# Statistics moved into the expert layers, and the recurrence's biases, pushes and unread products re-placed

**Trace summary.** The page is one execution under the profiler, slowest core; times in us unless marked ns, Lnnn a source line. Parts: engine busy times, 40 slices in busy tenths (PEclk is TensorE's granted clock), DMA queues, the critical chain, the costliest instruction groups (busy, mean ns, idle before and its releaser), DMA issues. The chain is left out here.

```text
span 3584.4 us, 62057 instructions
## 1 busy us (share of the span) xinstructions
PE 2626.0 (73%) x17302; PEld 2229.8 (62%) x17302; DVE 2003.3 (56%) x7125; ACT 1419.6 (40%) x4085; POOL 886.3 (25%) x884
## 2 busy tenths in 40 slices
PE   1853999166488489999999649992551498958877
PEld 1753999155488477777777549992441375537767
DVE  3675355334626857777767743543447796236633
ACT  1531777111187343333223116662662264224433
POOL 0115754300153300000000067554332132022100
PEclk9975999667599779999999759996775699978899
DMA  5121444200434122223232214431110122000034
GB/s 191 53 76 62 134 122 116 71 0 0 112 99 123 48 88 83 95 100 111 102 113 72 58 57 121 108 104 53 41 35 2 39 94 92 0 15 0 0 109 129
DMA packets 243796, 271.35 MB, mean 76 GB/s; under 512 B 41828, under 2 KB 193892, under 8 KB 243556
## 3 DMA queue, kind: packets, MB, share of 16 engines
q1 hardware_dynamic: 221796, 222.27, 19.7%
q0 software_dynamic: 21760, 46.18, 4.2%
HBM read 183.42 MB, written 81.27 MB: 74 GB/s over the span
## 5 line engine op out<-in xcount | busy, mean ns | idle before, releaser
L1469 PE MATMUL _scan_ps_reset_candidate<-x,ident 128*128 128x256 f32 x1024 | 358.1, 434 | 0.0
L648 ACT ACTIVATE top_hidden<-top_ps_up,top_b_up 128x128 f32<-128x128 f32 x960 | 274.8, 369 | 103.4 <-PE top_ps_up L577 96.8
L577 PE MATMUL top_ps_up<-top_rows_t,top_w_up_here 128*128 128x128 f32 x1920 | 259.4, 279 | 0.3
L504 POOL IOTA top_expert_number_int<- 128x8 int32 x2 | 0.3, 138 | 1045.1 <-POOLq L84 1045.1
L585 PE MATMUL top_ps_out<-top_w_down,top_hidden 128*128 x1920 | 254.4, 276 | 1.0 <-DVE top_out L784 1.0
L526 POOL DMA_INDIRECT top_rows_back<-sorted_out,top_slot x192 | 188.9, 984 | 218.5 <-DMA sorted_out<-top_out 136.9
L577 PEld LDWEIGHTS top_ps_up<-top_rows_t,top_w_up_here 128*128 128x128 f32 x1920 | 238.2, 195 | 1.9 <-ACT top_rows_t L631 1.1
L585 PEld LDWEIGHTS top_ps_out<-top_w_down,top_hidden 128*128 128x128 f32 x1920 | 234.5, 193 | 1.5 <-issue 1.5
L784 DVE TENSOR_TENSOR top_out<-top_ps_out,top_b_down 128x128 f32<-128x128 f32 x240 | 69.4, 289 | 242.9 <-PE top_ps_out L585 242.9
L1574 ACT ACTIVATE recur_scan_reset<-_scan_ps_reset_candidate,recur_scan_bias 128x32 f32<-128x32 f32 x256 | 73.6, 288 | 322.4 <-PE _scan_ps_reset_candidate L1469 322.4
L577 PE MATMUL glu_ps_up<-glu_rows_t,glu_w_up_here 128*128 128x128 f32 x1408 | 190.4, 279 | 4.3 <-DVE glu_hidden L774 3.6
(11 more groups left out here) (465 smaller groups left out, 6828.1 us busy)
## 6 DMA issues: line engine op xcount, KB each, us to landing
recur_adj_adj<-adj_band_scaled SPq DMA_DIRECT2D x32, 896.0 KB, 4.5
slice_weights<-make_sw SPq DMA_DIRECT2D x32, 512.0 KB, 2.6
spread_sw<-slice_weights SPq DMA_DIRECT2D x32, 512.0 KB, 3.6
recur_scan_push_adj<-in_push_adj SPq DMA_DIRECT2D x62, 256.0 KB
top_rows<-sorted_in SPq DMA_DIRECT2D x120, 128.0 KB
sorted_out<-top_out SPq DMA_DIRECT2D x120, 128.0 KB
recur_adj_adj<-in_far_adj SPq DMA_DIRECT2D x28, 512.0 KB, 3.9
sorted_in<-table_zeros SPq DMA_DIRECT2D x20, 576.0 KB
```

The source lines that it names most:

```text
L577: last = nc.tensor.matmul(ps_u[n % 2][:, c * P:(c + 1) * P], w_here[n % 2][:, c * P:(c + 1) * P], g_t[n % 2][:], start=True, stop=True)
L648: last = nc.scalar.activation(hid[n % 3][:, c * P:(c + 1) * P], ps_u[n % 2][:, c * P:(c + 1) * P], ACT.Relu, bias=bu[:, bass.ds(expert[n] ...
L1469: return nc.tensor.matmul(out, lhs, rhs, start=start, stop=stop, skip_group_check=True)
```

**Timings so far.**

| What | us |
|---|---|
| Median of 3 runs (lowest to highest) | 3584.59 (3574.09 to 3592.02) |
| The profiled execution's own time / its span in the profile | 3586.57 / 3584.4 |
| Busy time: TensorE, VectorE, ScalarE | 2626.0, 2003.3, 1419.6 |
| Recurrence, from 1292 to 2006 of the span: stretch / TensorE busy in it | 714.00 / 711.18 |
| The same stretch: VectorE busy / ScalarE busy | 506.26 / 214.48 |
| Granted clock of TensorE from 1291 to 1300 / 1300 to 1400 / behind that | 0.50 / 0.83 / 1.00 |
| Two reset products that follow one another at the 0.50 clock | 1294.05, 1297.29 |
| Ahead of the third expert layer: first bn_stats / first normalised tile | 2022.73 / 2044.47 |
| Behind it: last bn_stats, at / first normalised tile of the next layer | 2476.52 / 2486.79 |

**Task.**

```python
def _layernorm(x, axis=-1, eps=1e-05):
    m = jnp.mean(x, axis=axis, keepdims=True)
    v = jnp.var(x, axis=axis, keepdims=True)
    return (x - m) / jnp.sqrt(v + eps)
...
def _L2_gnn_ref(h_e, adj, W_ioux, b_ioux, W_iouh, b_iouh, W_coux, b_coux, W_couh, b_couh):
    ...
    norm_adjT = jnp.swapaxes(adj, 1, 2) * dinv[:, :, None]
    def step(h, i):
        x = jnp.take(h_e, i, axis=1)
        row = jnp.take(norm_adjT, i, axis=1)
        x_par = jnp.einsum('bj,bjd->bd', row, h)
        iou = x @ W_ioux.T + b_ioux + x_par @ W_iouh.T + b_iouh
        r, z = jnp.split(iou, 2, axis=1)
        r, z = (jax.nn.sigmoid(r), jax.nn.sigmoid(z))
        hc = jnp.tanh(x @ W_coux.T + b_coux + x_par * r @ W_couh.T + b_couh)
        h_new = z * x_par + (1.0 - z) * hc
        h = jax.lax.dynamic_update_slice(h, h_new[:, None, :], (0, i, 0))
        return (h, None)
    h_out, _ = jax.lax.scan(step, h_e, jnp.arange(n))
    return h_out
...
    x = x + _L0_gnn_ref(_layernorm(x, axis=-1), adj, ...)
    x = x + _L0_ffn_ref(_layernorm(x, axis=-1), ...)
    x = x + _L1_gnn_ref(_layernorm(x, axis=-1), adj, ...)
    x = x + _L1_ffn_ref(_layernorm(x, axis=-1), ...)
    x = x + _L2_gnn_ref(_layernorm(x, axis=-1), adj, ...)
    x = x + _L2_ffn_ref(_layernorm(x, axis=-1), ...)
    x = x + _L3_gnn_ref(_layernorm(x, axis=-1), adj, ...)
    x = x + _L3_ffn_ref(_layernorm(x, axis=-1), ...)
```

**Change tried.** Six of the statistics stages are taken out. Their work moves into the expert layers: moments are taken part by part ahead of the normalisation, with ScalarE's square root between ScalarE's other work, and the statistics for the following layer at the layer's end. The late adjacency load is cut into 16 pieces, two with each load of rows. In the recurrence the biases no longer stand in the activations: the normalised inputs get plus 1, and the input weights get the summed bias less their column sum, divided by 128 (the normalised inputs themselves sum to zero). The transposes and near pushes come behind the candidate product, both halves of a long push stand side by side at u = 3, the unread products are shortened by what useful products stand beside them, and 16 unread products run ahead of the first node.

```diff
--- before
+++ after
+LATE_PIECES = 16
...
                             sp.wait_ge(sent[p], 16 * top * PARTS[p])
-                            if late and p + 1 == len(PARTS):
-                                late(sp)
                     if m >= 2:
                         sp.wait_ge(g_t_ps, 2 * m - 2)
                     sp.dma_start(g[m % 2][:], core.sorted_in[2 * m * P:(2 * m + 2) * P, :].rearrange("(t p) d -> p t d", p=P)).then_inc(g_loaded[m % 2], 16)
+                    piece = 2 * (m - Q0[-1] // 2)
+                    if late and 0 <= piece < LATE_PIECES:
+                        late(sp, piece)
+                        late(sp, piece + 1)
...
-                for n in range(FIRST_GROUP[2]):
+                def root_of(k, a, b):
+                    act.wait_ge(variance, k + 1)
+                    nc.scalar.activation(root[:, a:b], root[:, a:b], ACT.Sqrt).then_inc(rooted, 1)
+                root_of(0, 0, STARTS[1])
+                for n in range(4):
+                    keep_y_t(n)
+                root_of(1, STARTS[1], STARTS[2])
+                for n in range(4, FIRST_GROUP[2]):
                     keep_y_t(n)
                 exp_of(0)
+                root_of(2, STARTS[2], TILES)
                 for n in range(FIRST_GROUP[2], GROUPS_ROUTED):
                     keep_y_t(n)
                 exp_of(1)
...
+                root_of(3, 0, TILES)
...
+                def variance_of(a, b):
+                    mean, even, odd = core.mean[:, a:b], core.parts[:, a:b, 0:3], core.parts[:, a:b, 3:6]
+                    mine.step(v.tensor_tensor(mean, even[:, :, 1], odd[:, :, 1], ALU.add))
+                    mine.step(v.tensor_scalar(mean, mean, 0.5, None, ALU.mult))
+                    mine.mark(v.tensor_tensor(root[:, a:b], even[:, :, 2], odd[:, :, 2], ALU.add))
+                    mine.step(v.tensor_tensor(half_gap[:, a:b], mean, odd[:, :, 1], ALU.subtract))
+                    mine.step(v.tensor_tensor(half_gap[:, a:b], half_gap[:, a:b], half_gap[:, a:b], ALU.mult))
+                    mine.step(v.scalar_tensor_tensor(root[:, a:b], root[:, a:b], 1.0 / D, half_gap[:, a:b], ALU.mult, ALU.add))
+                    v.tensor_scalar(root[:, a:b], root[:, a:b], LN_EPS, None, ALU.add).then_inc(variance, 1)
+                def inverse_root(k, a, b):
+                    dve.wait_ge(rooted, k + 1)
+                    mine.step(v.reciprocal(core.rstd[:, a:b], root[:, a:b]))
+                def moments(p):
+                    a, b = STARTS[p], STARTS[p] + PARTS[p]
+                    for t in range(a, b):
+                        last = v.bn_stats(core.parts[:, t, :], core.x[:, t, :])
+                    last.then_inc(parts_done, 1)
+                    dve.wait_ge(parts_done, p + 1)
+                    variance_of(a, b)
                 def normalise(p):
+                    inverse_root(p, STARTS[p], STARTS[p] + PARTS[p])
...
+                moments(0)
                 normalise(0)
+                moments(1)
                 normalise(1)
                 dve.wait_ge(gate_loaded, 32)
                 choose(0)
                 assign(0)
+                moments(2)
...
+                v.engine_nop().then_inc(parts_done, 1)
+                dve.wait_ge(parts_done, 4)
+                variance_of(0, TILES)
+                inverse_root(3, 0, TILES)
...
-    def load(sp, j):
-        for i in range(HALVES):
-            sp.dma_start(quarters[j][i][:], adj[:, j * P:(j + 1) * P, i * P:(i + 1) * P].rearrange("b p n -> p b n")).then_inc(loaded, 16)
+    EACH = LATE_PIECES // HALVES
+    BATCH = B // EACH
+    def load_late(sp, piece):
+        i, b = piece // EACH, piece % EACH * BATCH
+        sp.dma_start(quarters[1][i][:, b:b + BATCH, :], adj[b:b + BATCH, P:2 * P, i * P:(i + 1) * P].rearrange("b p n -> p b n")).then_inc(loaded, 16)
     with st.block() as block:
         @block.sync
         def _(sp):
-            load(sp, 0)
-    return quarters, loaded, lambda sp: load(sp, 1)
+            for i in range(HALVES):
+                sp.dma_start(quarters[0][i][:], adj[:, 0:P, i * P:(i + 1) * P].rearrange("b p n -> p b n")).then_inc(loaded, 16)
+    return quarters, loaded, load_late
...
-                    nc.scalar.activation(y_t[:, n // LANES, :, n % LANES], ps_y[s][:, 0:N], ACT.Copy).then_inc(y_t_kept, 1)
+                    nc.scalar.activation(y_t[:, n // LANES, :, n % LANES], ps_y[s][:, 0:N], ACT.Copy, bias=1.0).then_inc(y_t_kept, 1)
...
+WARM_UP = 8
...
-                with nc.allow_non_contiguous_dma("six columns of bias"):
-                    sp.dma_start(bias[:, 0, 0:2], col(b_ioux, 2)).then_inc(loaded, 16)
-                    sp.dma_start(bias[:, 1, 0:2], col(b_iouh, 2)).then_inc(loaded, 16)
-                    sp.dma_start(bias[:, 0, 2:3], col(b_coux, 1)).then_inc(loaded, 16)
-                    sp.dma_start(bias[:, 1, 2:3], col(b_couh, 1)).then_inc(loaded, 16)
+                for k, (gates, cand_bias) in enumerate(((b_ioux, b_coux), (b_iouh, b_couh))):
+                    sp.dma_start(bias[:, k, 0:2 * P], row(gates, 2 * P)).then_inc(loaded, 16)
+                    sp.dma_start(bias[:, k, 2 * P:3 * P], row(cand_bias, P)).then_inc(loaded, 16)
...
-                def fill(g, first=False):
-                    mm(idle_rc[(g + 1) % 2], core.ident[:], core.x[:, 0:2, :], start=first)
+                def fill(g, tiles=2, first=False):
+                    if tiles > 0:
+                        mm(idle_rc[(g + 1) % 2][:, 0:tiles * P], core.ident[:], core.x[:, 0:tiles, :], start=first)
+                for k in range(WARM_UP):
+                    fill(0, first=k == 0)
                 pe.wait_ge(loaded, 128)
+                mm(ps_tr[:, 0:3 * P], core.ones[:], wx[:].rearrange("p g f -> p (g f)"), start=True, stop=True).then_inc(wx_columns, 1)
+                for k in range(WARM_UP):
+                    fill(0)
+                pe.wait_ge(wx_ready, 1)
...
                     mm(part[:, 0, :, u, :], wh[:, 0, :], sums).then_inc(r_ps, 1)
                     mm(ps_z[:, :, u, :], wh[:, 1, :], sums).then_inc(z_ps, 1)
+                    for ks, quad in far_steps[t, 0]:
+                        far_quad(ks, k + 1, quad, ks == k)
+                    fill(g, 2 - len(far_steps[t, 0]))
+                    pe.wait_ge(xr_ready, t + 1)
+                    mm(part[:, 1, :, u, :], wh[:, 2, :], xr[:]).then_inc(cand_ps, 1)
+                    useful = len(far_steps[t, 1])
                     if u == 0 and s >= 0:
                         transpose_rows(s)
-                    for ks, quad in far_steps[t, 0]:
-                        far_quad(ks, k + 1, quad, ks == k)
-                    fill(g, t == 0)
-                    pe.wait_ge(xr_ready, t + 1)
-                    mm(part[:, 1, :, u, :], wh[:, 2, :], xr[:]).then_inc(cand_ps, 1)
-                    fill(g)
+                        useful += 1
+                    if u == 3 and s in PUSHING_FAR and len(pushed_targets(s)) > 4:
+                        useful += 2
+                    fill(g, 2 - useful)
+                    if u == 1 and s in PUSHING:
+                        push_near(s)
                     if u == 3 and first_taken <= g + 1 < GROUPS_ALL:
                         pe.wait_ge(arrived_taken, g)
+                    if u == 3 and s in PUSHING_FAR:
+                        push_rows(s, 0, True)
+                        push_rows(s, 1, True).then_inc(pushed_rest, 1)
                     for ks, quad in far_steps[t, 1]:
                         far_quad(ks, k + 1, quad, ks == k)
-                    if u == 0 and s - 1 in PUSHING_FAR:
-                        push_rows(s - 1, 1, True).then_inc(pushed_rest, 1)
-                    if u == 1 and s in PUSHING:
-                        push_near(s)
                     if u == 2 and g + 1 < GROUPS_ALL:
                         own_part(g + 1, 0)
                         own_part(g + 1, 2)
-                    if u == 3 and s in PUSHING_FAR:
-                        push_rows(s, 0, True)
                     if u == 3 and g + 1 < GROUPS_ALL:
                         pe.wait_ge(z_ready, t + 1)
                         own_part(g + 1, 1)
...
-                    a(r[:], part[:, 0, :, u, :], ACT.Sigmoid, bias=bias[:, 0, 0:1]).then_inc(r_ready, 1)
+                    a(r[:], part[:, 0, :, u, :], ACT.Sigmoid).then_inc(r_ready, 1)
                     act.wait_ge(z_ps, t + 1)
-                    a(z[t % 2][:], ps_z[:, :, u, :], ACT.Sigmoid, bias=bias[:, 0, 1:2]).then_inc(z_ready, 1)
+                    a(z[t % 2][:], ps_z[:, :, u, :], ACT.Sigmoid).then_inc(z_ready, 1)
                     act.wait_ge(cand_ps, t + 1)
-                    a(cand[:], part[:, 1, :, u, :], ACT.Tanh, bias=bias[:, 0, 2:3]).then_inc(cand_ready, 1)
+                    a(cand[:], part[:, 1, :, u, :], ACT.Tanh).then_inc(cand_ready, 1)
...
-                v.tensor_tensor(bias[:, 0, :], bias[:, 0, :], bias[:, 1, :], ALU.add).then_inc(b_ready, 1)
                 mine = Own(dve, own, 0, 0)
```

(25 more changed lines are left out.)

**Effect.** The edit saved 3.9% of the run time.

The changed kernel takes 3444.41 us as the median of four runs (3440.49 to 3445.81), against 3579.34 us for the kernel before beside it (3573.14 to 3592.02). The ratio is 0.961, with a 95% interval of 0.9579 to 0.9642: 135 us less. The forecast was 3450 us, within 3400 to 3510.

The account below looks back on a forecast made before the run. The recurrence's chain of dependent nodes was taken as delayed by side work ahead of ready products in TensorE's queue. Recurrence 102, late load 10 and statistics 23 us sum to 135 us, giving 3450 us, within 3400 to 3510.

Parts of the forecast that it names:

- The step on the queue: Recurrence, TensorE's queue: side work ahead of ready products delays the chain; the new order takes most of 0.37 us per node.
- whether the halves of a push overlap: Recurrence, long push at u = 3: 0.91 us for 384 columns, more if the two halves don't overlap; gives some gain back.
- The step on the activations: Recurrence: without a per-row operand, the two activations on the chain each lose up to 0.09 us.
- The sum for a node: Recurrence: up to 0.5 us per node, taken as 0.40 after some is given back; about 102 us over 256 nodes.
- The step on the 16 warm-up products: Ahead of the recurrence's first node: the 16 unread products roughly pay for themselves.
- The load of the adjacency's second half, in pieces: Outside the recurrence: the late load held TensorE's rows back up to 14.0 us; pieces should save about 10.
- The statistics: Three expert layers: about 7 us gained ahead and 2 behind each, 27, less ScalarE's function changes, say 23 us.
- The stages outside the recurrence: Late load in pieces and statistics in the expert layers: 10 and 23 us, together 33 us gained.
- The rival, a clock that falls with fewer unread products: Recurrence: shorter unread products and 64-row pushes drop the clock to 0.50, 115 us more, 3667 us; chance of slower 0.03.

**Why the prediction was right in its sum, and where its steps were off.**

**The main cause.** The gain is the recurrence's: it fell from 713.0 to 604.2 us for 256 nodes, 108.8 of the 141.7 us between the two traces. Most of that is the order of TensorE's queue. With the old order put back into the changed kernel the time rose by 69.5 us, to 3513.91 us, the recurrence by 73.9, and a node that begins a group of four (u = 0) took 3.40 us, as before the change. Of the order, 38.8 us are the unread products that are shortened where useful ones stand (with full ones the kernel took 3483.17 us), and 18.4 us are the two halves of a long push that run side by side (with the halves apart it took 3462.8 us). The activations without a per-row operand hold some 30 us beside the new order: with the operand back the kernel took 3476.26 us.

**The step on the queue: right.** The forecast read, from a queue that was busy for 711 of 714 us and from the timeline of one group, that side work stood ahead of products that were ready, and that most of 0.37 us for a node could be had. The old order put back cost 0.29 us for a node (73.9 / 256). The forecast weighed whether the halves of a push overlap and left that open; they do: 384 columns for both halves took 0.92 us, for one 0.91. In the whole recurrence the pushes of 384 columns were busy for 12.7 us before and for 6.4 after, each pass at 535 ns in both (groups by form, first before, then after):

```profile
L1469 PE MATMUL recur_scan_ps_sums<-recur_scan_push_adj,recur_scan_rows 64*128 64x384 f32 x28 | 12.7, 535 | 0.0
```

```profile
L1522 PE MATMUL recur_scan_ps_sums<-recur_scan_push_adj,recur_scan_rows 64*128 64x384 f32 x28 | 6.4, 535 | 0.0
```

The Trainium skill, TensorEngine Tiling (Array Packing), section Key Properties, says that different tiles of the array can run products in parallel; this trace agrees, as both halves of 64 rows end 0.01 us later than one alone.

**The step on the activations: right in kind, smaller where the queue decides.** The forecast took the 90 ns from another stage, where the same copy took 365 ns with a per-row operand (there a scale) and 275 without. In the recurrence the activations went from 288 to 198 ns, the same 90. The Trainium skill, ScalarE: Activation LUTs, section What ACT_TABLE_LOAD costs, gives 93 ns for such an operand; this trace agrees with its 90. Two of them in 256 nodes would be 46 us. With the operand put back the recurrence took 37.5 us more, but about 7 of these are a fall of the granted clock to 0.50 over five nodes; some 30 are the operand's, as the tanh hides in the nodes in which TensorE's own queue is last. Beside the old order the shorter activations are worth less: behind the first 14 nodes the kernel before was 18.6 us slower than the changed kernel with the old order, and only the activations differ there.

**The sum for a node: 0.40 us forecast, 0.42 measured** (108.8 / 256), and the agreement is in part luck. Of the 108.8 us, 73.9 are the order, and about 20 the activations beside the old order. The remaining 15 are a slow start that is gone, and the forecast had no term for it: before, the first 11 nodes ran at a granted clock of 0.50 and took 43.2 us, where they took 26.8 in the changed kernel with the old order, at 1.00. Without that the gain is 0.37 us for a node. Order and activations overlap by about 10 us: alone they were worth 73.9 and some 30, together some 94.

**The step on the 16 warm-up products: right for them, but the price of the start and what it gave were missed.** They were said to pay roughly for themselves, and without them the kernel took 3443.66 us against 3444.41. But the start of the recurrence grew by 7.8 us, mostly for another reason, which the forecast didn't price: without these products 16.0 us still passed from the first weight load to the first sigmoid, against 9.5 before. In that time the biases now arrive as broadcast rows, a product sums the weights' columns and VectorE changes the weights. The 15 us of the slow start more than offset that, and they are not the warm-up's alone: without it the changed kernel had only four nodes at the clock of 0.50, and its recurrence took 3.9 us more.

**The load of the adjacency's second half, in pieces: 10 us forecast, 11.5 measured** with the two large transfers put back. TensorE's longest wait for rows in that layer was 14.0 us before, 0.5 after and 13.4 with the large transfers back.

**The statistics: mis-sized.** The forecast took 7 us for the front of each expert layer and 2 behind it, less something for ScalarE's changes of function, 23 in all. The first row was sent 12.8, 11.2 and 13.6 us earlier in the three layers, 37.6 in all, and behind them little came (0.8 us behind the third, nothing behind the first). The term left out a wait that the trace before shows: VectorE normalised all of two parts, and then stood idle until the first part's logits came from TensorE, for 4.48, 5.06 and 4.79 us in the three layers. Part after part, the logits are there when VectorE has the second part done, and none of the three layers shows the wait after. VectorE's timeline at that place, before in the second expert layer, then after in the third:

```profile
950.08 0.36 DVE L695 TENSOR_TENSOR top_logits<-top_ps_up,top_gate_b 128x192 f32<-128x192 f32 x1 [5.06 <-PE top_ps_up L543]
```

```profile
1911.61 0.36 DVE L734 TENSOR_TENSOR top_logits<-top_ps_up,top_gate_b 128x192 f32<-128x192 f32 x1
```

Without the wait 8.3, 6.1 and 8.8 us are left, near the 7 of the forecast: the third part's moments, which now stand behind the first part's rows, and the barrier at the end of the stage. These shares are read from the traces; no run put the stages back.

**What closed the sum.** The stages outside the recurrence gave about 50 us instead of 33, and the recurrence 109 instead of 102. Against that, 7.8 us went at its start, and the layers behind the last expert layer, whose code is the same, took 9.6 us more in the trace (1107.2 instead of 1097.6). All six altered kernels show that too, by 7.6 to 11.6 us, so it is no chance of one run after; the kernel before was traced once. The loss is spread: 3.1 us of it come up to the first normalised tile behind the attention, 2.7 between that and the first product of the slice layer's sums, the rest behind. TensorE's granted clock was lower in some stretches there (0.71 instead of 0.77 in the fourth 100 us, 0.80 instead of 0.84 in the ninth) and higher in others (0.95 instead of 0.92 in the seventh). Why is left open. The last 7 us by which the traces differ more than the medians are the traced execution of the kernel before, which took 3586.57 us. So the sum of 135 us came out by terms that were off in opposite ways, which is luck.

**The rival, a clock that falls with fewer unread products.** It did not come in the changed kernel: the granted clock is 1.00 in the recurrence after (0.97 before), with 97 us less of unread products, and TensorE was still busy for 598.67 of 605 us. But the changed kernel with the per-row operand put back had such a fall once, for about 20 us, while TensorE was busy; it cost about 7 us of the 115 that the rival named for a whole recurrence at 0.50. Whether fewer unread products make it more likely was not tried.

**What to carry to other kernels.**

In a chain that shares an engine's queue with side work, filler that keeps the engine busy should shrink by what useful work stands beside it; else it lengthens the chain in just the places that are full (38.8 us here). Two products that each use half of the rows of the array belong side by side in the queue, where the second was nearly free here (0.92 us for both, 0.91 for one), and a per-row operand on an activation in a chain is worth moving into the data (some 30 us here for 90 ns twice in 256 nodes). Price the preparation of such a move as well: without the warm-up products the first sigmoid still came 16.0 us after the first weight load, 6.5 us more than before.

**What was not expected of the hardware.**

In the kernel before, TensorE ran the first 11 nodes of the recurrence at a granted clock of 0.50 while it was busy nearly all the time. It had stopped for 8.3 us and begun again at 1288.57; the clock rose only at about 1334, some 45 us later (same columns as in the stretch above):

```profile
1291.00:1334.00 43.00, 42.42 (x139) 32.00 (x139) 21.41 (x122) 10.55 (x36) 0.00 (x0) 0.50 0.32 118
```

In the changed kernel without the warm-up products TensorE began again at 1253.28, after a wait of 13.25 us, and the clock was back at about 1270, some 17 us later. What made the difference was not tried.

In the changed kernel with the per-row operand put back, the clock fell from 1.00 to 0.50 at about 1713 and rose again before 1734, with TensorE busy for 9.86 of the 10 us ahead and for all of 18 us in it. So being busy neither kept the clock up there nor raised it soon at the start. What made it fall is left open.
